# Second-chunk attention values as all keys times block 0 plus masked keys times a value difference, one packed load of constants, and a reordered schedule

### What does this kernel compute?

```python
x = x + 0.5 * ffn(layernorm(x))                 # sequence 0 only has FFN tokens (256 tokens in all)
def attn(h):
    q, k, v = split(h @ Wqkv.T)
    mask = (j <= i) & (i - j < 128)             # each query sees exactly 128 keys once i >= 127
    p = softmax(where(mask, rope(norm(q)) @ rope(norm(k)).T / 4, -inf))
    attn_out = p @ v
    # per head and per chunk of 128 tokens: gradients of a gated MLP, new w0, w1, w2, then its output
    w0n = w0 + (dgate * l0).T @ k_;  w2n = w2 + (dhpre * l2).T @ k_;  w1n = w1 + (v_ * l1).T @ hid
    ttt = (silu(q_ @ w0n.T) * (q_ @ w2n.T)) @ w1n.T
    return (attn_out + rmsnorm(ttt)) @ Wo.T
x = x + attn(layernorm(x))
x = x + 0.5 * ffn(layernorm(x))
```

### Which lines change?

For a second chunk the product becomes `P_all * V0 + (P * keep_cur) * (V1 - V0)`. ScalarE now copies the transposed exponentials unmasked for every block, and VectorE makes only the copy masked to the current block. GpSimd computes `V1 - V0` once for each second chunk. The ones that sum the exponentials stay for block 0 and are zeros for block 1. The four loads of constants become one, the mask shrinks by one quarter and is loaded later. All four step lists are reordered; TensorE's begins with the first attention block (P1, P2) rather than with the routing coefficients (C) and a feed-forward unit.

```diff
 STEPS = {
     "pe": """
-        G1 C F P1 P2 F F D P4 F F F D F PR D S F P3 D P1 S P2 T D S F Ta V S T D F V D P4 D F T PR D D V S
+        P1 G1 P2 C F F F P4 F D F PR F F P3 D P1 S P2 D D S Ta F P4 S F T D V D D PR F T D D V F Tb S D D T
...
     "dve": """
-        G G1 G C L L P1 R F P1 P2 F F F F N F F N2 S F S G1 Z S P2 F Ta F K S N F S Tb FE N2 L Tc1 P1 Tc2 S
+        C G L G L G1 P1 R P2 F F F F N N2 F P1 F S F Z P2 S F Ta F K F N S G1 F Tb N2 S Tc1 FE L F Tc2 P1 S
...
-    elif engine == "act":
-        index["T"] = [(n, u) for n, u in units if ORDER[n][1] == 0]
...
-            sp.dma_start(mask[:], mask_d).then_inc(l_mask, 16)
...
                 if i == 2:
+                    sp.dma_start(mask[:], mask_d).then_inc(l_mask, 16)
...
-                    pool.memset(vS[:, :, :, :, HD:2 * HD], 1.0).then_inc(consts, 1)
+                    pool.memset(vS[:, :, 0, :, HD:2 * HD], 1.0).then_inc(ones_ready, 1)
+                    pool.memset(vS[:, :, 1, :, HD:2 * HD], 0.0).then_inc(ones_ready, 1)
...
                     pool.tensor_tensor(f2, f1[:], off, ALU.add).then_inc(f_ready, 1)
+                    b, t = ORDER[n]
+                    if t:
+                        pool.tensor_tensor(kv_heads(b, 1), kv_heads(b, 1), kv_heads(b, 0), ALU.subtract)\
+                            .then_inc(vdiff_ready, 1)
...
-            act.dma_start(ident[:], ident_d).then_inc(l_ident, 16)
-            act.dma_start(idx_i[:], idx_d).then_inc(l_route, 16)
-            act.dma_start(topw[:], topw_d).then_inc(l_route, 16)
-            act.dma_start(small[:], small_d).then_inc(l_small, 16)
+            act.dma_start(consts[:], consts_d).then_inc(l_consts, 16)
             act.dma_start(xs[:, 1], x_d[1].rearrange("(t p) d -> p t d", p=P)).then_inc(l_x[1], 16)
...
                 elif kind == "T":
                     q = n * NUNIT + step[2]
-                    dve.wait_ge(pT_psum, q + 1)
-                    if q >= 2:
-                        dve.wait_ge(pv_done, q - 1)
-                    dve.tensor_tensor(heads(pT[:, q % 2, 0], HU, P), heads(PT[:], HU, P),
-                                      keep_prev.unsqueeze(1).broadcast_to([P, HU, P]), ALU.mult)
+                    dve.wait_ge(pT_ready, q + 1)
                     dve.tensor_tensor(heads(pT[:, q % 2, 1], HU, P), heads(PT[:], HU, P),
-                                      keep_cur.unsqueeze(1).broadcast_to([P, HU, P]), ALU.mult).then_inc(pT_ready, 1)
+                                      keep_cur.unsqueeze(1).broadcast_to([P, HU, P]), ALU.mult).then_inc(pTcur_ready, 1)
...
-                        pe.wait_ge(consts, 1)
+                        pe.wait_ge(ones_ready, 2)
+                    if t:
+                        if u == 0:
+                            pe.wait_ge(vdiff_ready, len([m for m in range(n + 1) if ORDER[m][1]]))
+                        pe.wait_ge(pTcur_ready, NUNIT * len([m for m in range(n) if ORDER[m][1]]) + u + 1)
```

More of the change, by code:

```diff
@@ L52 @@
 NPAR = 6 * D + FD + 3 * NH
+NCONST = P + 48 + 2 + E + 4 * TOPK
 MASKED = -1.0e30
@@ L83 @@
-        Tc1 G1 D F Tc2 V S P3 T F P1 S V P2 O1 S T F O2 Ta S V F T O3 D V D P4 T F PR V D S F Tb T S V Tc1 T
-        D D P3 Tc2 S F O1 Ta S V O2 D O3 T F V T Tb F V Tc1 T F Tc2 D V F O1 D D O2 D O3 D""",
-    "act": """
[L86 to L91, removed]
@@ L92 @@
-    "dve": """
-        G G1 G C L L P1 R F P1 P2 F F F F N F F N2 S F S G1 Z S P2 F Ta F K S N F S Tb FE N2 L Tc1 P1 Tc2 S
[L94 to L98, removed]
+        P1 G1 P2 C F F F P4 F D F PR F F P3 D P1 S P2 D D S Ta F P4 S F T D V D D PR F T D D V F Tb S D D T
@@ new lines @@
+        G1 Tc1 V F Tc2 T P3 S P1 V F P2 O1 S Ta F T O2 D D F D S F O3 V Tb T F P4 V S T PR Tc1 F P3 Tc2 V P1
+        F T S P2 V S O1 T F Ta V S O2 D D D D O3 T F P4 Tb S D V Tc1 F Tc2 T PR D V S T P3 S V D O1 D T O2 V
+        O3 S P1 T P2 S Ta V G1 F P4 T F V Tb F Tc1 PR T Tc2 F P3 S P1 P2 S V Ta F O1 D D D T S D V O2 T O3
+        Tb V S Tc1 T F Tc2 P4 V PR F S P3 T F P1 V S T F P2 O1 S D Ta D O2 V F T O3 S V P4 D T F Tb V D T
+        Tc1 PR D V S Tc2 G1 P3 S F P1 S T P2 O1 F D Ta S D O2 V F T O3 D F V D D T F V P4 Tb F T Tc1 PR F
@@ new lines @@
+        Tc2 V S P3 F O1 Ta S T O2 D D D V S T F O3 V Tb T S F Tc1 V D T Tc2 F V D O1 D O2 D O3 D""",
+    "act": """
+        P1 G1 P2 CX Q F F P4 N F F F F PR F P3 P1 P2 Q F Ta S N S T P4 E V F F T PR F S V T G1 Tc1 V S F Tc2
+        P3 T V P1 F S P2 Ta F O2 T S F F N Q V S T F P4 V T PR Tc1 F P3 Tc2 S V F P1 T S V P2 E T V F O2 Ta
+        S Q F T P4 N S Tc1 S V Tc2 T F PR V T P3 V S S T O2 V P1 T P2 Ta S V G1 F N P4 Q T S F F V Tc1 Tc2
+        PR P3 F P1 T S P2 Ta V E S T V O2 F T S Q N V Tc1 T S F P4 V PR F Tc2 T P3 S F P1 V T F S P2 Ta O2 S
+        V F T V N Q T P4 S V F T Tc1 PR V Tc2 G1 P3 S P1 S F P2 T F Ta V O2 E S F T Q N F V T F S P4 V F T
+        Tc1 PR F Tc2 P3 V S F Ta T S V O2 T S F V T F S Tc1 V T Tc2 F V O2""",
@@ new lines @@
+    "dve": """
+        C G L G L G1 P1 R P2 F F F F N N2 F P1 F S F Z P2 S F Ta F K F N S G1 F Tb N2 S Tc1 FE L F Tc2 P1 S
+        Tc3 F L O1 S P2 F Ta F T S P1 F O3 N Tb T F S N2 Tc1 T F Tc2 Tc3 F T S S Z O1 K Ta F O3 P2 S Tb F S
+        Tc1 N F Tc2 N2 S Tc3 S O1 FE L L P1 O3 G L S S G1 P1 P2 Ta F N F Tb F Tc1 N2 Tc2 Tc3 S F P1 Z S Ta K
+        T O1 P2 S T Tb F S O3 Tc1 T N F L N2 F S T Tc2 F S Tc3 T F O1 S P2 Ta T O3 F S T N G Tb F T Tc1 N2
+        G1 S Tc2 S P1 Tc3 S F Z O1 P2 F Ta FE F K F S O3 F N Tb F Tc1 N2 F Tc2 S Tc3 O1 F S T Ta S T O3 F Tb
+        T S F Tc1 T Tc2 Tc3 O1 F O3 FE""",
@@ L99 @@
     "pool": """
-        R G G L F L P2 Q F F NR F F N F F F P2 Q F NR F Ta F N L Tc2 F P2 Q NR Ta F F L N Tc2 F F F P2 Q F
-        NR Ta F N F F F Tc2 L L G Q P2 Ta F NR N L F F Tc2 P2 F F Ta Q F NR N Tc2 F F F P2 Q F NR Ta G N F L
-        Tc2 F F P2 Q F NR Ta F F N F Tc2 Ta F F F F Tc2 F""",
+        R G L L P2 Q F F NR N F F G F F F P2 Q NR F F Ta F F N L Tc2 L F F F P2 Q Ta F F NR N Tc2 F F F P2
+        Ta Q F NR N Tc2 F F L G L Q P2 Ta F NR N Tc2 L F F P2 F Ta Q NR N L F F Tc2 F F F P2 Q Ta NR N G Tc2
@@ L103 @@
+        F F F F P2 Q F Ta F NR N F Tc2 F F F Ta F Tc2 F F""",
 }
@@ L132, with build @@
 SCHEDULE = {engine: number(engine, kinds) for engine, kinds in STEPS.items()}
-def build(nc, x_d, wff_d, wqkv_d, wo_d, w02_d, w1_d, idx_d, topw_d, par_d, ident_d, mask_d, small_d, out_d):
+def build(nc, x_d, wff_d, wqkv_d, wo_d, w02_d, w1_d, par_d, consts_d, mask_d, out_d):
     ctx = ExitStack()
@@ L151, in build @@
         par = sb("par", [P, NPAR])
-        ident = sb("ident", [P, P])
-        small = sb("small", [P, 48 + 2 + E])
-        mask = sb("mask", [P, 4 * P])
+        consts = sb("consts", [P, NCONST])
+        ident, small = consts[:, 0:P], consts[:, P:P + 48 + 2 + E]
+        topw = consts[:, NCONST - 4 * TOPK:NCONST - 2 * TOPK]
+        idx_i = consts[:, NCONST - 2 * TOPK:NCONST].bitcast(I32)
+        mask = sb("mask", [P, 3 * P])
         cosw = sb("cosw", [P, 2, 512])
@@ L166, in build @@
         xs = sb("xs", [P, B, 2, D])
-        idx_i = sb("idx_i", [P, 2, TOPK], I32)
-        topw = sb("topw", [P, 2, TOPK])
         coef1 = sb("coef1", [P, 2, TOPK, E])
@@ L254, in build @@
         add_mask, before_mask = mask[:, 0:P], mask[:, P:2 * P].bitcast(I32)
-        keep_prev, keep_cur = mask[:, 2 * P:3 * P], mask[:, 3 * P:4 * P]
+        keep_cur = mask[:, 2 * P:3 * P]
         qknw, scl, off = par[:, 0:512], par[:, 512:1024], par[:, 1024:1536]
@@ L260, in build @@
         l_x = [sem(f"l_x{b}") for b in range(B)]
-        l_route, l_par, l_small, l_ident, l_mask = (sem(n) for n in ("l_route", "l_par", "l_small", "l_ident", "l_mask"))
+        l_consts, l_par, l_mask = (sem(n) for n in ("l_consts", "l_par", "l_mask"))
         l_wqkv, l_wo, l_init = (sem(n) for n in ("l_wqkv", "l_wo", "l_init"))
@@ L264, in build @@
         stored = sem("stored")
-        zeroed, consts, trig_ready = sem("zeroed"), sem("consts"), sem("trig_ready")
+        zeroed, ones_ready, trig_ready = sem("zeroed"), sem("ones_ready"), sem("trig_ready")
         coef_ready, coefx_psum, coefx_ready = (sem(n) for n in ("coef_ready", "coefx_psum", "coefx_ready"))
@@ L285, in build @@
             sem(n) for n in ("scores_ready", "nmax_ready", "exp_done", "pT_psum", "pT_ready", "pv_done"))
+        pTcur_ready, vdiff_ready = sem("pTcur_ready"), sem("vdiff_ready")
         oS_ready, o_psum, attn_ready, y_ready, yT_psum, yT_ready, wo_psum, x2_ready = (
@@ L588, in _ @@
                 if kind == "C":
-                    dve.wait_ge(l_route, 32)
-                    dve.wait_ge(l_small, 16)
+                    dve.wait_ge(l_consts, 16)
                     pick = coef1[:].rearrange("p t k e -> p (t k) e")
                     link(dve.tensor_tensor(pick, expert_no.unsqueeze(1).broadcast_to([P, 2 * TOPK, E]),
-                                           spread(idx_i[:].rearrange("p t k -> p (t k)"), 2 * TOPK, E), ALU.is_equal))
```

(36 more changed lines are left out.)

### Where does the old version spend its time?

The page is one execution under the profiler, slowest core; times in us unless marked ns, Lnnn a source line. Parts: engine busy times, 40 slices in busy tenths (PEclk is TensorE's granted clock), DMA queues, the critical chain, the costliest instruction groups (busy, mean ns, idle before and its releaser), DMA issues.

```text
span 277.5 us, 6774 instructions
## 1 busy us (share of the span) xinstructions
PE 256.9 (93%) x2474; PEld 212.0 (76%) x2474; DVE 210.6 (76%) x631; ACT 134.1 (48%) x406; POOL 145.0 (52%) x206
## 2 busy tenths in 40 slices
PE   0299999999999999999879999999999999999996
PEld 0279878878687978887559878886878788788794
DVE  2184566998988857876686799988979788699953
ACT  1025457564654367354384662357535386643320
POOL 7018925863289238543279512975792356721431
PEclk9999999999999999999999999999999999999999
DMA  7999800000000000000000000000000000000001
GB/s 269 396 334 409 355 2 4 0 4 0 2 22 0 2 0 4 20 2 0 2 0 2 2 2 0 22 0 2 4 0 2 1 2 19 4 2 0 15 8 57
DMA packets 6224, 13.69 MB, mean 49 GB/s; under 512 B 2096, under 2 KB 4272, under 8 KB 6192
## 3 DMA queue, kind: packets, MB, share of 16 engines
q1 hardware_dynamic: 5344, 12.90, 12.3%
q10 hardware_dynamic: 848, 0.37, 0.5%
HBM read 12.22 MB, written 1.05 MB: 48 GB/s over the span
## 4 chain that ended last, share of the span: by engine, by line
PE 77%; DVE 11%; DMA 3%; ACT 3%; issue 3%; POOL 2%; ACTq 1%; DVEq 0%; POOLq 0%
PE GU L836 24%; PE DN L847 10%; PE XY L869 5%; PE PT L942 4%; PE PT L930 4%; PE SC L919 4%; PE SC L912 3%; DMA small<-small_dram 3%; PE XY L1013 3%; PE XY L871 3%; PE SC L836 3%; PE XY L997 2%; PE TR L966 2%; PE XY L983 2%; PE XY L1019 1%
## 5 line engine op out<-in xcount | busy, mean ns | idle before, releaser
L836 PE MATMUL GU<-fxT,wff 128*128 128x128 f32 x640 | 81.8, 282 | 0.9 <-DVE fb L645 0.7
L836 PEld LDWEIGHTS GU<-fxT,wff 128*128 128x128 f32 x640 | 76.4, 195 | 5.4 <-DVE fb L645 2.3
L396 POOL TENSOR_TENSOR fh<-fb,coefx 128x256 f32<-128x256 f32 x44 | 32.7, 751 | 45.0 <-DVE fb L645 34.9
L847 PE MATMUL DN<-wff,fh 128*128 128x256 f32 x176 | 44.0, 384 | 0.0
L476 ACT ACTIVATE fth<-GU 128x256 f32<-128x256 f32 x40 | 15.4, 385 | 39.7 <-PE GU L836 39.6
L847 PEld LDWEIGHTS DN<-wff,fh 128*128 128x128 f32 x176 | 31.2, 190 | 4.2 <-issue 1.1
L644 DVE SCALAR_TENSOR_TENSOR fb<-fth,GU 128x256 f32<-128x256 f32 x40 | 16.7, 417 | 6.4 <-ACT fth L476 5.4
L546 ACT ACTIVATE pS<-SC,nmax 128x128 f32<-128x128 f32 x64 | 18.3, 372 | 6.2 <-DVE nmax L723 6.2
L546 ACT ACTIVATE pS<-pS,nmax 128x128 f32<-128x128 f32 x64 | 20.2, 394 | 1.3 <-DVE nmax L713 1.2
L930 PE MATMUL PT<-ident,pS 128*128 128x128 f32 x128 | 19.7, 277 | 0.6 <-ACT oS L560 0.5
L645 DVE TENSOR_TENSOR fb<-fb,GU 128x256 f32<-128x256 f32 x40 | 16.8, 421 | 1.4
(11 more groups left out here) (152 smaller groups left out, 541.7 us busy)
## 6 DMA issues: line engine op xcount, KB each, us to landing
wff<-wff_dram SPq DMA_DIRECT2D x11, 768.0 KB, 10.2
out<-xs SPq DMA_DIRECT2D x8, 128.0 KB, 1.8
par<-par_dram SPq DMA_DIRECT2D x1, 806.0 KB, 8.4
wqkv<-wqkv_dram SPq DMA_DIRECT2D x1, 780.0 KB, 6.1
xs<-x_dram SPq DMA_DIRECT2D x3, 256.0 KB, 12.6
mask<-mask_dram SPq DMA_DIRECT2D x1, 256.0 KB, 8.9
xs<-x_dram ACTq DMA_DIRECT2D x1, 256.0 KB, 11.4
wo<-wo_dram SPq DMA_DIRECT2D x1, 256.0 KB, 12.4
```

The source lines that it names most:

```text
L396: pool.tensor_tensor(heads(fh[:, m % 3], 2, P), heads(fb[:, m % 2], 2, P), coefx[:, t * P:(t + 1) * P].unsqueeze(1).broadcast_to([P, 2, P] ...
L836: mm = pe.matmul(gate_up(m)[:, (2 * g + a) * P:(2 * g + a + 1) * P], wff[:, 2 * i + a, (2 * g + k) * P:(2 * g + k + 1) * P], fxT[:, t, k * ...
L847: mm = pe.matmul(DN[:, 0:D], fh[:, m % 3, a * P:(a + 1) * P], wff[:, 2 * i + a, 2 * D:3 * D], start=(i == 0 and a == 0), stop=(i == NU - 1 ...
```

### How fast was the old version?

| quantity | value |
|---|---|
| time, median of 3 runs | 279.69 us (278.29 to 283.09) |
| profiled execution, its own time | 279.31 us |
| span in the trace | 277.5 us |
| TensorE (PE) busy | 256.9 us, 93% |
| VectorE (DVE) busy | 210.6 us, 76% |
| ScalarE (ACT) busy | 134.1 us, 48% |
| GpSimd (POOL) busy | 145.0 us, 52% |
| PE share of the chain that ended last | 77% |
| PE busy in 0 to 7, 7 to 14, 14 to 21 us | 0.66, 1.71, 6.53 us |
| PE busy in the six stretches of 35 us from 35 to 245 us | 34.62, 34.51, 33.54, 33.26, 34.21, 34.99 us |
| PE busy in 245 to 277 us | 29.21 us |

### What was expected?

The prediction took TensorE to bound the kernel where the change acts. From 279.7 us it took 1 us for the start and 0.8 us for the middle, near 277.9 us; likeliest 277.8 us, range 273.8 to 280.8 us.

### What happened to the run time?

Change in run time: +1.2%.

The changed kernel takes 283.39 us (median of 20 runs, 282.34 to 283.88), and the kernel before 279.68 us: a ratio of 1.0124, with a 95% interval of 1.0106 to 1.0141. It is slower by about 3.7 us. The profiled execution took 282.47 us, with a span of 280.7 us.

A forecast was written before the change was run, and what follows sets the result against it.

The forecast's parts named there:

- the lighter VectorE and the new order give back 0.5 to 1 us in the middle: Middle of the kernel, TensorE busy from 35 to 245 us: lighter VectorE and reordered lists were allowed a gain of 0.5 to 1 us.
- the start gains about 1 us: Start: one packed load brings constants and sequence 1 earlier, TensorE starts near 10.7 instead of 12.3 us, leaving about 1 us.
- the 11 us taken from VectorE lie almost wholly off the path: Masked copies: VectorE loses 16 of 0.68 us, 11 us in all, claimed to save almost nothing as TensorE hardly waits for them.
- The way to the slower side that was named: Second chunks' V: ScalarE's copy, then VectorE's, left bare 16 times adds 9.6 us, about 288 us; slower by over 2%: chance 0.04.

### Why was the prediction wrong?

The prediction said 277.8 us, 1.9 us below the kernel before; the changed kernel took 283.4 us against 279.7 us. The main cause is the reordering of the step lists, which the prediction had taken as a small gain. With the lists of before and everything else of the change kept, the kernel takes 278.4 us: the new order costs 5.0 us, and the rest of the change under the old order brings about 1.2 us.

- **That the lighter VectorE and the new order give back 0.5 to 1 us in the middle: this is the step that failed.** It was a guess about four reordered lists, made from idle time alone, without laying the new lists beside the trace. With the old order up to about 117 us and the new one behind it the kernel took 280.7 us, so behind that point the new order costs 2.3 us, and ahead of it 2.7 us, each uncertain by 1 to 1.5 us. In the traces TensorE's idle time from 35 to 245 us rose from 4.87 to 7.28 us, where it was to fall by 0.5 to 1 us. In 140 to 175 us alone it rose from 1.74 to 4.70 us, and in the other five stretches of 35 us together it fell by 0.5 us.
- **What happens at 140 us.** At the start of the second feed-forward pass the new lists have ScalarE make fxT, the transposed input of that pass, behind four exponentials and a copy, and they leave TensorE fewer scores, transposes and products for the stretch in which VectorE works through the gradients. TensorE idles 0.48 and then 1.85 us, the granted clock falls to a mean of 0.59 in the next three microseconds, and one unit takes 3.43 instead of 2.05 us. The Trainium skill, page "TensorE: Matmul & The Clock Gate", section "Part 1: The HAM clock gate", says that the array's clock passes at half rate, 1.2 GHz, when the engine has lately been idle and at 2.4 GHz once it has been busy; this trace agrees, with 3.43 us mostly at the lower level against 2.05 us. With that one copy moved behind four exponentials in the kernel before, the time rose from 279.6 to 282.5 us with the same picture. But with the copy moved forward in the changed kernel the time stayed at 283.8 us: the next unit then waited 2.50 us for VectorE, and the clock fell there in seven of ten executions; the three in which it didn't took 282.2 to 282.8 us. Between 152 and 175 us the changed kernel's TensorE idles another 2.4 us, 0.9 us of them in one wait for VectorE's masked copy; in the kernel before it idles 0.3 us there, and with the old lists under the rest of the change 1.3 us. So it is the whole stretch that is packed worse, not one step.
- **That the start gains about 1 us: also missed.** The loads came nearly as forecast: the constants 3.1 us after issue, sequence 1's statistics at 8.80 us instead of 14.08. TensorE began at 11.26 us where 10.7 was forecast. Then, between 21 and 35 us, 1.1 us went to a wait for GpSimd's rotary product and 0.5 us to one for a gated unit, so that its idle time up to 35 us was 12.85 us, against 12.44 before: nothing was left. The room was larger than the prediction saw. With the old lists, which open with the routing coefficients and a feed-forward unit, the same loads brought the first feed-forward unit to 8.43 us from 12.77, and the idle time up to 35 us to 8.28 us. The new list waits for sequence 1 with work at hand that needs only the constants and sequence 0: VectorE had the routing coefficients ready at 5.2 us. As to why four small loads were slow: the Trainium skill, page "DMA: Bandwidth & Descriptors", section "Queues, rings and completion order", says that each DMA engine takes turns between its queues packet by packet. The rows don't speak against it: the profile counts 848 packets on the ACT queue before and 416 after for the same 0.37 MB, beside the large loads of the other queue, and the last of the constants landed 3.1 instead of 8.6 us after issue. That the turns are the reason is not shown, and no run changed the packing alone.
- **That the 11 us taken from VectorE lie almost wholly off the path.** This fits the trace of the kernel before, where no listed wait of TensorE's products was for a masked copy. It doesn't hold for the new order. There, with the masked copies of before put back, the kernel took 287.1 us: under the new order the new arithmetic is worth some 3.7 us by the medians (2.6 us by the ratios), and TensorE's wait for masked copies is 3.3 us without it and 1.3 us with it. The prediction read the slack from a schedule that the change replaced.
- **The way to the slower side that was named** (ScalarE's and VectorE's copies in turn, 9.6 us) did not come about. TensorE's waits for the two in the changed kernel are 0.3 and 1.3 us.

What stays open: with the old lists the start saves 4.2 us of idle time by 35 us, yet the total gains only about 1.2 us over the kernel before, and the span in the traces 1.0 us (277.5 to 276.5). In the traces 1.9 us of it are lost again as idle time from 152 to 245 us (3.01 against 1.11 us; the longest wait there is 1.3 us for a gated unit of VectorE), and TensorE is busy 1.2 us longer with the same 2474 matmuls, part of it at the start (the first projection takes 2.36 instead of 1.98 us). The idle time from 152 to 245 us is about as large under the new lists (2.90 us), in other waits. Under the old lists it may come from the sixteen new copies of ScalarE, which had been put into the old list by a simple rule, from their places, or from GpSimd's value difference; none of these was tried alone. With the new lists up to 104 us and the old ones behind, the kernel took 286.6 us and stalled where the lists are joined, so the share of 2.7 us for the first part was measured from one side only.

### What carries over to other kernels?

When a change replaces the fixed order of several engines, treat the order as the change: lay each new list beside the trace, and look at the places where one stream ends and the next needs a chain over three engines. An engine with little slack should open with the work whose inputs land first, and its independent steps should be kept for the stretches in which another engine works through a chain.

### What did the runs show of the hardware that was not expected?

- The granted clock fell behind short idle times: 0.48 and 1.85 us within some 4 us at the start of the changed kernel's second feed-forward pass, after long stretches with PE over 95% busy. The kernel before, with its idle time in pieces of 0.48, 0.75 and 0.47 us at the same place, kept 1.00 in its trace; but 5 of 25 of its executions show a mean of 0.993 or 0.994, so that it can fall there or elsewhere too. All 20 executions of the changed kernel show 0.994. With the copy of fxT moved forward in the changed kernel, three of ten executions kept a granted clock of 1.00; their spans were 280.4 to 281.0 us, against 281.7 to 282.9 us for the others. With that copy moved behind the exponentials in the kernel before they were 279.4 to 279.9 us against a median of 280.7 us for the others. So a fall goes with some 1 to 1.7 us; how fast the start was is mixed into this.
- At the start the granted clock's records say 1.00, and yet TensorE is slow: the same four matmuls of 512 columns take 3.14 us at 12.39 us and 1.98 us at 133.86 us of the changed kernel's span, as its timeline shows. How long this lasts differs between executions: in the trace with the copy moved forward, whose lists are the same at the start, the four take 3.78 us, and the next four 1.91 us where they took 1.07 us in the changed kernel's trace.

```profile
12.39 3.14 PE L866 MATMUL XY<-wqkv,xnT 128*128 128x512 f32 x4
...
133.86 1.98 PE L866 MATMUL XY<-wqkv,xnT 128*128 128x512 f32 x4
```

```profile
12.38 3.78 PE L866 MATMUL XY<-wqkv,xnT 128*128 128x512 f32 x4
15.96 1.91 PE L868 MATMUL XY<-wqkv,xnT 128*128 128x268 f32 x4
```

- One step of VectorE's gradients, 0.43 us in the median of its eight runs in the changed kernel, took 1.16 us at 142.5 us. In the kernel before it took 1.15 us at 142.3 us and 1.39 us at 50.6 us. GpSimd ran an elementwise operation of 1.27 us beside it all three times. This is read from the traces and was not tried.
